# Statistics of the last four x tiles moved into the edge checks, and the edge rows turned later, in a graph layer with a routed FFN

### What does this kernel compute?

```python
x = x + gnn(layernorm(x), src, dst, edge_weight)   # x@W_gcn, weighted segment_sum by dst, @W_fc.T
x = x + moe(layernorm(x))                          # softmax router, top 2 of 8, gelu(x@W1)@W2
```

### What does the change do?

On VectorE, `norm_x(2)`, the statistics of tiles 6-9, stands after the window comparison (L742) and before the clip of the weights (L743), no longer behind the reduction of `bad` (L752), which releases the edge rows. On TensorE, `turn_edges()` stands in loop step 7, no longer in step 5: behind the turn of tile 7 and the product of tile 6, ahead of the turn of tile 8.

```diff
@@ VectorE
             step(dve.tensor_tensor(ok_win[:, :, :], clip[:, :, :], rel[:, :, :], ALU.is_equal))
+            norm_x(2)
             dve.tensor_scalar(clip[:, :, :], w_row[:, :, :], -W_MAX, W_MAX, ALU.max, ALU.min)
...
             dve.tensor_reduce(bad[0:CT, :], w_slow[:, :, :], AX.XY, ALU.max, apply_absolute_value=True)\
                .then_inc(s_rows, 1)
-            norm_x(2)
@@ TensorE
                 if t:
                     product_x(t - 1)
-                if t == X_PARTS[1][1] - 1:
+                if t == X_PARTS[2][0] + 1:
                     turn_edges()
```

### What does the profiler show before the change?

How to read it: one execution, slowest core, us unless ns; L and a number is a source line. 1 busy time by engine, 2 the same in 40 slices (tenths; PEclk the granted TensorE clock), 3 DMA queues, 4 the chain that set the end, 5 groups by cost and what they waited for, 6 DMA issues and landing times.

```text
span 291.6 us, 5952 instructions
## 1 busy us (share of the span) xinstructions
PE 219.4 (75%) x2126; PEld 187.5 (64%) x2126; DVE 180.9 (62%) x400; ACT 115.0 (39%) x222; POOL 57.0 (20%) x65
## 2 busy tenths in 40 slices
PE   0395999998979599998692049999999999970000
PEld 0395999997969599996591038777777777740000
DVE  0699998999998968943566833333333344312834
ACT  5464575645445444633440033444444444420000
POOL 3242200000000000000000362222222221066770
PEclk9998999999999779999755558999999999997555
DMA  6997804422422322510330043444454444259597
GB/s 201 334 260 129 135 2 146 135 85 78 137 76 81 123 77 48 217 38 1 119 136 0 0 143 108 147 147 146 144 149 147 150 148 136 74 149 288 171 292 270
DMA packets 22408, 39.12 MB, mean 134 GB/s; under 512 B 2800, under 2 KB 8886, under 8 KB 22378
## 3 DMA queue, kind: packets, MB, share of 16 engines
q1 hardware_dynamic: 15802, 22.41, 23.1%
q0 software_dynamic: 4960, 14.04, 19.0%
q10 hardware_dynamic: 1616, 2.26, 2.4%
HBM read 26.44 MB, written 12.26 MB: 133 GB/s over the span
## 4 chain that ended last, share of the span: by engine, by line
PE 55%; DVE 18%; DMA 10%; POOL 5%; ACT 5%; issue 4%; POOLq 1%; DVEq 0%; ACTq 0%
PE bank L1257 13%; PE bank L1270 10%; PE bank L1163 8%; PE bank L1144 7%; PE bank L1202 4%; DMA stage<-in_L_ffn_W 4%; PE bank L1244 4%; POOL xn L511 3%; DVE stats L700 3%; DMA xs<-in_x 2%; DVE w_h L880 2%; DMA xT<-y_slots,slot_i 2%; PE bank L1079 2%; PE bank L1188 2%; ACT w_h L554 2%
## 5 line engine op out<-in xcount | busy, mean ns | idle before, releaser
L1257 PE MATMUL bank<-xT_h,w_h 128*128 128x128 f16 x576 | 46.0, 225 | 0.3 <-DVE xT_h L1004 0.3
L1257 PEld LDWEIGHTS bank<-xT_h,w_h 128*128 x576 | 40.2, 99 | 5.9 <-issue 1.3
L1144 PE MATMUL bank<-key_w,one_src 128*128 128x60 f16 x648 | 41.7, 235 | 0.0
L1163 PE MATMUL bank<-xg,adj 128*126 128x128 f32 (+1 forms) x320 | 40.6, 284 | 1.0 <-ACT adj L595 0.8
L1144 PEld LDWEIGHTS bank<-key_w,one_src 128*128 128x128 f16 x648 | 39.4, 115 | 1.7 <-issue 1.1
L1163 PEld LDWEIGHTS bank<-xg,adj 128*126 128x126 f32 (+1 forms) x320 | 38.0, 193 | 1.9 <-ACT adj L595 1.6
L1004 DVE TENSOR_TENSOR xT_h<-bank,xT_h 128x512 f16<-128x512 f32 x24 | 16.6, 692 | 34.2 <-ACT xT_h L653 34.2
L1270 PE MATMUL bank<-w_h,adj 128*128 x144 | 34.9, 378 | 0.1
L499 POOL DMA_INDIRECT xt_in<-x_rows,node_i x24 | 23.2, 966 | 55.4 <-PE bank L1244 52.2
L595 ACT ACTIVATE adj<-bank 128x420 f32<-128x420 f32 (+1 forms) x47 | 24.4, 526 | 16.3 <-PE bank L1144 16.2
L489 POOL TENSOR_TENSOR one_src<-one_src,cst 128x270 f16<-128x270 f16 x2 | 1.9, 983 | 129.6 <-DVE one_src L971 129.6
(11 more groups left out here) (152 smaller groups left out, 290.8 us busy)
## 6 DMA issues: line engine op xcount, KB each, us to landing
stage<-in_L_ffn_W SPq DMA_DIRECT2D x16, 512.0 KB, 3.8
y_slots<-stage SPq DMA_DIRECT2D x24, 256.0 KB, 2.0
xs<-in_L_gnn_b_fc POOLq DMA_DIRECT2D x10, 256.0 KB, 7.2
x_rows<-xn SPq DMA_DIRECT2D x10, 256.0 KB, 2.1
out<-xs SPq DMA_DIRECT2D x9, 256.0 KB
xs<-in_x ACTq DMA_DIRECT2D x2, 768.0 KB, 7.3
xs<-in_x SPq DMA_DIRECT2D x1, 768.0 KB
y_slots<-cst SPq DMA_DIRECT2D x3, 256.0 KB, 2.6
```

Source lines behind the costliest of these rows:

```text
L1144: ins = pe.matmul(o, one_src[:, r, q, :, u], key_w[:, r, q, :, :, k, u].rearrange("p h s -> p (h s)"), start=(k == 0), stop=(k == 1))
L1163: ins = pe.matmul(AGG[0:m, 0:HID], adj[:, g % 2, b, 0:m], xg[:, b, :], start=(b == 0), stop=(b == TILES - 1))
L1257: ins = pe.matmul(HPRE[m % 2][:, f * P:(f + 1) * P], w, xT_h[:, m % SB, x_h, k, :], start=(i == 0), stop=(i == len(terms) - 1))
```

### How fast was the old version?

| what | us |
|---|---|
| median of three runs (293.0 to 295.0) | 295.0 |
| the profiled execution: its time, its span | 293.46, 291.6 |
| VectorE, edge checks L743 to L752 | 19.46 to 22.15 |
| VectorE, statistics and scale of x tiles 6-9 (L700 to L711) | 22.07 to 25.79 |
| TensorE, end of the turned edge rows (L1055 to L1059) | 23.96 |
| TensorE, end of the last x product (L1079) | 35.07 |
| VectorE, end of one-hot batches 0, 1, 2 (L797) | 30.06, 34.05, 37.11 |
| ScalarE, idle until weight block 3 was loaded, before L554 at 50.48 | 0.96 |
| TensorE, VectorE, ScalarE busy in the whole span | 219.4, 180.9, 115.0 |

### What did the forecast say?

Up to 35 us the end waits for TensorE's x tiles, soon after for what VectorE hands on; VectorE's list 4.5 us later delays weight block 2, about 4 us late from there: 298.7 us, range 296.3 to 300.5.

### What happened to the run time?

Slower: a run takes 1.1% more time than it did.

The changed kernel takes 297.47 us (median of 6 runs, 296.15 to 297.99), the kernel before 293.99 us (6 runs, 292.71 to 295.0). The ratio is 1.0112, 95% interval 1.0071 to 1.0152: slower by about 3.3 us. A ratio is taken from fast runs alone, so three of the ten runs with the statistics moved alone and four of the 19 runs of the kernel before in the experiments, each over 1.5% above the fastest of its kernel, are left out of it, while every median is of all runs. The profiled execution after is the slowest of its six, 297.99 us with a span of 296.1; the one before took 293.46 with a span of 291.6.

What follows compares the result with a forecast made beforehand.

Steps and rivals of the forecast that it cites:

- the sum: Whole kernel: VectorE's list 4.5 us later delays block 2's load, all engines then about 4 us late, 298.7 us.
- The first steps: Up to VectorE's L757: tile 6 turned 2.7 us earlier, edge rows at 30.2 us, VectorE's list 4.5 us later.
- the first edge group would end some 1.9 us later: Group 0 on TensorE: one-hot batch 1 comes at 38.5 us, not 34.05, so the group ends some 1.9 us later.
- the load of weight block 2 would hold ScalarE's split and then the third aggregate: L880 moves from 42.25 to 46.75; block 2 lands near 51.7; its split starts 4.1 us later, aggregate at 49.06 behind.
- nothing later gives the delay back: After the third aggregate: all engines run about 4 us late; VectorE's gaps, 1.45 and 0.63 us, wait for late TensorE.
- The strongest rival of the forecast: Later weight loads and one-hots: slack absorbs VectorE's lag, TensorE's 1.0 us gain remains, 294.0 us; no separate chance given.
- The other rival: TensorE keeps its clock over the shorter gap: edge rows near 28.3 us, about 297 us; no separate chance given.

### Why was the prediction right, and where it was wrong?

The main cause of the measured slowdown is that the edge rows are turned 6.8 us later (end at 30.80 us, 23.96 before), so VectorE, which builds what the edge groups and the weight loads wait for, resumes its list (L757 and what follows) 5.13 us later, at 30.84 and not at 25.71. Both moves have a part in it: the statistics ahead of the checks make the rows ready 3.98 us later (26.13 for 22.15), and behind the turns of tiles 6 and 7 the rows then wait another 2.97 us for TensorE (29.10). Holding VectorE up by 4.54 us in the kernel before, with nothing moved, made it 1.0146 times as long; the change itself made it 1.0112 times as long. Across the traces the addition of the first sum of the edge groups (L890) follows VectorE's list:

| what was run | list from L757 later by | first sum's addition later by | time, us | ratio to before |
|---|---|---|---|---|
| statistics moved alone | 3.08 | 3.21 | 296.36 | 1.004 |
| the change | 5.13 | 5.58 | 297.47 | 1.0112 |
| turn of the edge rows moved alone | 7.92 | 8.52 | 301.04 | 1.0263 |
| nothing moved, VectorE held up | 4.54 | 5.82 | 298.83 | 1.0146 |
| the change, TensorE's gap filled | 3.39 | 3.29 | 297.71 | 1.0159 |
| the same, weight block 2 loaded earlier | 4.63 | 3.50 | 296.35 | 1.0095 |

The lags are each from one traced execution, the times from all runs; the interval for the statistics alone (0.9981 to 1.0099) holds 1. Point by point:

- The forecast was 298.7 us, 3.7 above the 295.0 known then, in a range of 296.3 to 300.5, with a chance of 0.70 for slower by over 1%. Measured: 297.47, 3.48 above the 293.99 of all six runs before, ratio 1.0112 with an interval from 1.0071. Direction and range held. That the two shifts are so close is in part luck: the sum let the delay reach the end through the load of a weight block, and in the changed kernel's trace it came through a stop and a slow stretch of TensorE, which the sum did not have.
- The first steps held within 0.7 us. The turn of tile 6 was to start 2.7 us earlier: 24.43 for 26.70, 2.27 earlier. The edge rows were to be turned at 30.2 us: 30.80. VectorE's list was to start 4.5 us later: 5.13, of which 0.27 was there ahead of the change. TensorE's x tiles were to end about 1.0 us earlier, and ended only 0.38 earlier (34.69 for 35.07).
- That the first edge group would end some 1.9 us later was wrong. This step took TensorE to go on with the group's 15th edge tile as soon as the second batch of one-hots is ready, which was at 39.19. TensorE waits at that place for all three chunks of edge columns as well (the wait for `s_edgesc` in its list), and the third chunk came at 40.17. TensorE went on at 40.23, and the first aggregate started at 41.90, 3.7 us later than before.
- Not foreseen was the clock of that aggregate. After a stop of 3.22 us the granted clock was 0.50 to 0.55, near the lower level of 1.2 GHz, and the aggregate took 4.29 us for 2.44. The Trainium skill, "TensorE: Matmul & The Clock Gate", section "What's actually happening", calls the slow level the default, which activity releases; the trace agrees, with 0.50 behind the stop and 1.00 from 31 to 46 us before, where nothing stopped.
- That the load of weight block 2 would hold ScalarE's split and then the third aggregate did not show in the changed kernel's trace: ScalarE split block 2 at 53.12 without waiting for its load, since TensorE was later still. But the path is real and close behind. With TensorE's gap filled, so that the first aggregate took 2.44 us again, the third waited 1.43 us for ScalarE, which had waited 1.20 us for the load, and the median did not fall (297.71 us). With block 2 then loaded earlier, the same aggregate waited for nothing and the time was 296.35 us. Two paths carry one delay: TensorE's stop with its slow aggregate, and the load path at nearly the same length. Taking away the first alone gains nothing that the medians show.
- That nothing later gives the delay back was nearly so. The traced shift is 5.58 us at the first sum and 5.35 at the router (L915); some 0.9 of it goes behind that, down to 4.5 us. The median shift is smaller, 3.48: the profiled execution of the changed kernel was the slowest of its six. How much of the rest is the clock at tiles 6 and 7 in single executions stays open.
- The strongest rival of the forecast, that slack in the weight loads and one-hots absorbs VectorE's lag and 294.0 us are left, did not come: the lag of 5.13 us reached the first sum as 5.58. There was some slack. In the kernel before the third chunk was ready at 35.04, and TensorE came to it near 36.5 (an estimate: the group started at 34.91, and its first 28 matmuls took 1.57 us, 33.51 to 35.08, in the trace with the gap filled), so that 1.4 us of the lag were absorbed there; the slow aggregate took 1.85 us back. The other rival, a TensorE at full clock from tile 6 on, was not seen in the changed kernel's trace: the granted clock was 0.63 from 24.43 to 29.10 us.

### What carries over to other kernels?

Before moving a stage behind other work on one engine, find who resumes only when it is done: trying to use TensorE's idle 2.74 us here made VectorE, the engine that feeds it, stand idle for 4.70 us. Read every wait at the place where the late data is consumed, not only that for the nearest operand: here the batch of one-hots was ready at 39.19 us, and the third chunk of edge columns, at 40.17, ended the wait. When two paths run close together, removing the one that the chain of waits names can give little, and the second shows itself only then: here the stop and the slow aggregate were gone, and the next wait was for a weight load.

### What was not expected of the hardware?

Whether TensorE's clock falls at one and the same place differs between executions. Before tile 6 it stood idle for 2.92 us in the changed kernel with TensorE's later gap filled and kept its full clock (1.00 from 24.3 to 29.0 us), while in the same kernel with weight block 2 loaded earlier, whose code for TensorE is the same up to there, it stood idle for 2.27 us and had a granted clock of 0.61 from 24.3 to 28.6. The edge rows were turned 1.3 us sooner in the first (28.91 for 30.16, by the start of the next turn). The Trainium skill, "TensorE: Matmul & The Clock Gate", section "What's actually happening", says that the same kernel measures 6, 11 or 14 slow matmuls from run to run; these two traces agree that the clock differs between executions of the same code.

TensorE's x products show what the level costs: one tile's product takes 1.06 us at the full clock and 1.91 to 1.96 at the slow one. A stop of only 0.95 us was followed by the slow level, too: with the statistics moved alone the granted clock was 0.60 and the aggregate took 3.96 us for 2.44. The same weight block, 512 KB, took 3.92 us to load with the gap filled and 5.30 in the kernel before with VectorE held up; there the next block's load was released 2.05 us before it landed, 0.67 us before with the gap filled. What made it longer stays open.
